# Slot attention on Trainium2: adding the weighted parts of the scores on VectorE before one transpose per batch

## The diff under test

VectorE now multiplies the base and carried parts first, into PT, and the four levels after them, packed, into a new buffer PL. It then adds the carried part to the base part in place, and the four levels one after the other to the right halves of their blocks, each add waiting for the one before. TensorE transposes the one sum that results, once for each batch, where it transposed five or six products for each batch.

```diff
--- before.py
+++ after.py
@@ -362,7 +362,8 @@
         Xend = ph.sb("Xend", [P, 2, B, D])
         AL = ph.sb("AL", [P, NL, B, HALF])
         AB = ph.sb("AB", [P, B, P])
-        PT = ph.sb("PT", [P, NX + 1, B, P])
+        PT = ph.sb("PT", [P, 2, B, P])
+        PL = ph.sb("PL", [P, NL, B, HALF])
         negmax = ph.sb("negmax", [P, B])
         bias = ph.sb("bias", [P, B])
         a = ph.sb("a", [P, B, D])
@@ -386,7 +387,7 @@
             "taps_in taps_halved taps_set g_floored ones_set zeros_set half3_set o_out "
             "pe_wk pe_vA pe_z pe_S pe_rows pe_aT pe_St pe_XR pe_P pe_SkT pe_O pe_proj pe_ss "
             "act_w act_kv act_z act_a act_XB act_XR act_Sk act_O act_piece act_tap act_tanh act_sq "
-            "dve_A dve_prod dve_max dve_bias dve_aF dve_PM dve_KV dve_conv dve_silu dve_ss dve_g1 "
+            "dve_part dve_sum dve_A dve_max dve_bias dve_aF dve_PM dve_KV dve_conv dve_silu dve_ss dve_g1 "
             "pool_c pool_n pool_l pool_XT pool_end").split()}
         w_in = [ph.sem(f"w_in{n}") for n in range(2)]
         g_in = [ph.sem(f"g_in{n}") for n in range(2)]
@@ -491,15 +492,12 @@
                 if isinstance(h, int):
                     pieces = min(pieces, NP * H)
                 pe_sums(pe, *early[:4], (0,), pieces)
-            pe.wait_ge(S["dve_prod"], s + 1)
+            pe.wait_ge(S["dve_sum"], NL * (s + 1) + st)
             after(pe, S["act_a"], s)
             if n == 1 and not last_head:
                 after(pe, S["dve_ss"], h + 2)
-            parts = NX + (n > 0)
             for b in range(B):
-                for x in range(parts):
-                    last = nc.tensor.matmul(UR[:, 0, b, :], PT[:, x, b, :], ident, is_transpose=True,
-                                            start=x == 0, stop=x == parts - 1)
+                last = nc.tensor.transpose(UR[:, 0, b, :], PT[:, 0, b, :], ident)
             last.then_inc(S["pe_rows"], 1)
             if early:
                 pe_sums(pe, *early[:4], (1, 2), pieces)
@@ -704,10 +702,20 @@
             e = n % 2
             dve.wait_ge(S["pe_S"], s + 1)
             after(dve, S["pe_rows"], s)
+            k = 1 + (n > 0)
+            added = NL * s + st - (n > 0)
+            nc.vector.tensor_tensor(PT[:, 0:k], UB[:, 0:k], FT[:, e, BP:BP + k], ALU.mult).then_inc(S["dve_part"], 1)
             for x, size in enumerate(LEVELS):
-                last = nc.vector.tensor_tensor(right(PT[:, x], size), together(UL[:, x], size), right(FT[:, e, 1 + x], size), ALU.mult)
-            k = 1 + (n > 0)
-            nc.vector.tensor_tensor(PT[:, NL:NL + k], UB[:, 0:k], FT[:, e, BP:BP + k], ALU.mult).then_inc(S["dve_prod"], 1)
+                last = nc.vector.tensor_tensor(together(PL[:, x], size), together(UL[:, x], size), right(FT[:, e, 1 + x], size), ALU.mult)
+            last.then_inc(S["dve_part"], 1)
+            dve.wait_ge(S["dve_part"], 2 * s + 1)
+            if n > 0:
+                nc.vector.tensor_tensor(PT[:, 0], PT[:, 0], PT[:, 1], ALU.add).then_inc(S["dve_sum"], 1)
+            dve.wait_ge(S["dve_part"], 2 * s + 2)
+            for x, size in enumerate(LEVELS):
+                after(dve, S["dve_sum"], added + (n > 0) + x)
+                last = nc.vector.tensor_tensor(right(PT[:, 0], size), right(PT[:, 0], size), together(PL[:, x], size), ALU.add)
+                last.then_inc(S["dve_sum"], 1)
             if ready:
                 dve_conv(dve, *ready, (1,))
             dve.wait_ge(S["pe_rows"], s + 1)
```

## The program it belongs to

```python
def gsa2_scan(q, k, v, w, g, beta):
    ...
    def step(carry, xs):
        Sk, Sv = carry
        q_t, k_t, v_t, w_t, g_t, b_t = xs
        gt = jnp.exp(g_t)
        bw = b_t[:, :, None] * w_t
        Sk = Sk * gt[:, :, None, :] + k_t[..., :, None] * bw[:, :, None, :]
        Sv = Sv * gt[..., None] + bw[..., None] * v_t[:, :, None, :]
        s = jnp.einsum('bhd,bhdm->bhm', q_t, Sk) * SCALE
        a = jax.nn.softmax(s, axis=-1)
        o_t = jnp.einsum('bhm,bhmd->bhd', a, Sv)
        return ((Sk, Sv), o_t)
```

## The kernel as it stood

| | us |
|---|---|
| median of 3 runs | 2298.43 |
| lowest and highest | 2294.83, 2304.9 |
| span of the profiled execution | 2301.0 |
| TensorE busy in the span | 1962.8 (85%) |
| VectorE busy | 1171.9 (51%) |
| ScalarE busy | 925.8 (40%) |
| GpSimd busy | 394.0 (17%) |

### One profiled run, no edit

The page is one execution under the profiler, slowest core; times in us unless marked ns, Lnnn a source line. Parts: engine busy times, 40 slices in busy tenths (PEclk is TensorE's granted clock), DMA queues, the critical chain, the costliest instruction groups (busy, mean ns, idle before and its releaser), DMA issues. The chain is left out here.

```text
span 2301.0 us, 31647 instructions
## 1 busy us (share of the span) xinstructions
PE 1962.8 (85%) x11112; PEld 1478.1 (64%) x11112; DVE 1171.9 (51%) x2793; ACT 925.8 (40%) x2020; POOL 394.0 (17%) x628
## 2 busy tenths in 40 slices
PE   5158989989988989899899988688889987788998
PEld 2027778777777777777777777255556653675665
DVE  3544666666666666666666653222244431364442
ACT  4534555555555555555555543233322212212121
POOL 0002233233323332332323231000000000000000
PEclk9678999999999999999999998577799997897999
DMA  1510000010010000000000000810000000000000
GB/s 62 147 47 1 28 1 29 29 30 1 28 30 14 15 30 28 2 29 28 30 1 28 19 10 2 234 55 37 0 1 1 0 0 32 1 1 0 1 0 19
DMA packets 75314, 60.54 MB, mean 26 GB/s; under 512 B 9666, under 2 KB 71683, under 8 KB 73731
## 3 DMA queue, kind: packets, MB, share of 16 engines
q1 hardware_dynamic: 75140, 58.33, 8.5%
HBM read 40.50 MB, written 17.83 MB: 25 GB/s over the span
## 5 line engine op out<-in xcount | busy, mean ns | idle before, releaser
L411 PE MATMUL gsa_V<-hT,gsa_weights 128*128 128x512 f32 x512 | 246.5, 626 | 96.1 <-DMA gsa_weights<-in_L_attn_a_Ww 50.2
L667 DVE SCALAR_TENSOR_TENSOR gsa_raw<-gsa_pieceT,gsa_taps,gsa_raw 128x1022 f32<-128x1022 f32 (+2 forms) x192 | 253.7, 1321 | 24.4 <-ACT gsa_raw L557 22.0
L708 DVE TENSOR_TENSOR gsa_PT<-gsa_UL,gsa_FT 128x128 f32<-128x128 f32 x256 | 56.5, 283 | 371.7 <-PE gsa_UB L485 266.5
L1169 PE MATMUL ffn_ps_up<-w_up,ffn_hc 128*128 128x512 f32 x512 | 235.5, 604 | 0.0
L411 PEld LDWEIGHTS gsa_V<-hT,gsa_weights 128*128 128x128 f32 x512 | 96.5, 199 | 211.2 <-issue 204.7
L794 POOL TENSOR_TENSOR gsa_XT<-gsa_FT,gsa_wT 128x128 f32<-128x128 f32 x256 | 224.4, 906 | 0.0
L792 POOL TENSOR_TENSOR gsa_XT<-gsa_FT,gsa_wT 128x256 f32<-128x256 f32 x64 | 46.7, 729 | 861.0 <-ACT gsa_FT L602 861.0
L456 PE MATMUL gsa_V<-const,gsa_g 128*128 128x128 f32 x1280 | 164.9, 276 | 0.0
L1235 ACT ACTIVATE ffn_tg<-ffn_ps_up 128x512 f32<-128x512 f32 x64 | 38.3, 598 | 297.2 <-PE ffn_ps_up L1169 297.2
L1169 PEld LDWEIGHTS ffn_ps_up<-w_up,ffn_hc 128*128 128x128 f32 x512 | 93.8, 193 | 99.6 <-issue 99.6
L456 PEld LDWEIGHTS gsa_V<-const,gsa_g 128*128 128x128 f32 x1280 | 154.4, 193 | 0.0
(11 more groups left out here) (247 smaller groups left out, 3792.6 us busy)
## 6 DMA issues: line engine op xcount, KB each, us to landing
g_scratch<-decay_g SPq DMA_DIRECT2D x16, 512.0 KB, 3.0
gsa_g<-g_scratch SPq DMA_DIRECT2D x16, 512.0 KB, 4.2
o_scratch<-gsa_o SPq DMA_DIRECT2D x16, 512.0 KB, 3.1
gate_o<-o_scratch SPq DMA_DIRECT2D x8, 1024.0 KB, 4.8
gsa_weights<-in_L_attn_a_Wq SPq DMA_DIRECT2D x16, 128.0 KB, 2.7
gsa_weights<-in_L_attn_a_Wk SPq DMA_DIRECT2D x16, 128.0 KB, 2.7
gsa_weights<-in_L_attn_a_Wv SPq DMA_DIRECT2D x16, 128.0 KB, 2.7
gsa_weights<-in_L_attn_a_Ww SPq DMA_DIRECT2D x16, 128.0 KB, 2.8
```

The source lines that it names most:

```text
L411: last = nc.tensor.matmul(Vproj[:, x * T:(x + 1) * T], weights[:, hp, names.index(order[p]), k, :], hT[:, k, x * T:(x + 1) * T], start=k = ...
L667: nc.vector.scalar_tensor_tensor(raw[:, :, back:T], pieceT[:, :, 0:T - back], taps[:, hp, j, KW - 1 - back:KW - back], raw[:, :, back:T], ...
L708: last = nc.vector.tensor_tensor(right(PT[:, x], size), together(UL[:, x], size), right(FT[:, e, 1 + x], size), ALU.mult)
L1169: last = nc.tensor.matmul(ps_up[:, q % 2, c * EQ // 2:(c + 1) * EQ // 2, :], hc[:, par, k], W["up"][:, k, q * EQ + c * EQ // 2:q * EQ + (c ...
```

## A guess before measuring

The loop that hands work round the engines, not TensorE's throughput, was taken to bound the steps. 43 us in 48 steps plus 10 in 16 first steps gave +53 us: 2350 us, range 2322 to 2375.

## Measured

The edit cost 3.6% of the run time.

| | before | after |
|---|---|---|
| median, us | 2301.66 (4 runs) | 2389.3 (4 runs) |
| span of the profiled execution, us | 2301.0 | 2389.7 |

The ratio is 1.036 (95% interval 1.034 to 1.039): the change made the kernel slower by about 87 us, against the +53 us forecast, and outside the range.

The account below looks back on a forecast made before the run.

Parts of the forecast that it names:

- That TensorE, 85% busy, does not set the step, and that a later maximum lengthens it in full: 64 slot-attention steps, 19.74 us mid-run: TensorE is one link of a loop; a delay ahead of the maximum lengthens the step.
- The adds: On VectorE ahead of the maximum: one add of 0.42 us, four of 0.28, 0.04 between them, about 1.65 us.
- The convolution's first tap, 1.27 us on VectorE, exposed behind the adds: VectorE before the maximum: the 1.27 us tap, hidden behind the transposes with 0.63 us to spare, still runs after the adds.
- The sum for the loop: Maximum about 2.8 us after the products instead of 1.83: +0.9 us in 48 steps, +0.65 in 16, +53 us.
- The granted clock: TensorE's two new pauses may cost granted clock; no term in the sum, only a reason for the range to 2375 us.

## Looking back

### Why the direction was right and the size too small

The change made the kernel slower, 2389.3 us against 2301.66, where 2350 us and a range of 2322 to 2375 had been forecast. The main cause: it takes ten transposes, 1.2 us in all, off TensorE in a step, of which only 0.72 us a step had been on the path, and puts five adds on VectorE, each waiting for the one before, which are all on it, 1.63 us a step. That is +0.91 us in a step of 19.74 us, and 51.6 us over 60 of the 64 steps. A second cost came with it: TensorE's clock was granted at half (1.2 GHz) more often, for 123 us instead of 27 in those steps. What the steps took beyond their undisturbed lengths, called the excess here, rose with it by 30 us. About 7 us more lie outside these steps and are not explained.

- **That TensorE, 85% busy, does not set the step, and that a later maximum lengthens it in full: right.** With the adds left out, the transposes removed brought 19.74 us down to 19.02, not to the 18.6 us or less that a step bound by TensorE's throughput would have had with the 1.2 us of transposes gone; and in the kernel after TensorE still waits 0.95 us at the end of the step for GpSimd's products with the next decay factors, as before.
- **The adds: right.** Forecast 0.42 us for the wide one and 0.28 us for each narrow one, with 0.04 us between them, 1.65 us together, though these terms add up to 1.70; the trace has 0.416 and 0.292 us, 1.71 us from the start of the first add to the end of the last, and 1.63 us from the end of the products, as the first add starts 0.08 us before it. The Trainium skill (VectorE: DVE Perf Modes, section "The DRAIN you can't avoid") reports a chain of eight copies that took as long with a semaphore after each as with one at the end. Here each add also waits for the semaphore of the one before, and that was not free: four such adds took 1.27 us, four products of the same shape with no wait between them 0.87 us. The adds read both inputs from SBUF and the products one from PSUM, and what of the 0.40 us is the wait was not told apart.
- **The convolution's first tap, 1.27 us on VectorE, exposed behind the adds: right.** It had been hidden beside the twelve transposes with 0.63 us to spare. With the tap moved behind the maximum, the maximum came 0.57 us sooner after the score matmuls.
- **The sum for the loop: right.** Forecast +0.9 us in 48 steps and +0.65 us in 16, +53 us. Measured at full granted clock: 19.74 to 20.65 us in two of a head's four steps, from the score matmuls to the maximum 3.35 to 4.26 us, and in a head's first step 3.12 to about 3.83.
- **The granted clock: the step that failed.** The prediction named TensorE's new pauses as something that "may cost granted clock", gave it no term in the sum, and left it inside a range that ended at 2375. It cost 30 us (excess over undisturbed steps 11.1 us before, 40.9 after), and with it the time left the range. The reason given for it was wrong as well. With both new pauses (1.22 us ahead of the transposes of the sum, 0.42 us ahead of those of the exp) filled by idle transposes the kernel took 2393.8 us and kept 45.8 us of excess. With the new pauses left open it took 2356.7 us when two thin stretches that the old kernel has as well were made thick instead: two waits of about 1 us in a head's last step, filled with idle transposes, and 16 products of one column in a head's first step, made 128 columns wide. Then the excess was 9.7 us and the granted clock stayed at 1.00. The kernel before with the same filling took 2296.0 us on the same chip, so that 60.7 us are left between the two, 50.6 of them in the undisturbed steps, against the 53 us forecast for the loop alone.

So the clock falls where the kernel before was thin already: in a head's last step, behind the 1.14 us in which TensorE waits for VectorE's products of the exp and the decay factors, and in a head's first step, behind 16 products of one column. The Trainium skill (TensorE: Matmul & The Clock Gate, "Part 1: The HAM clock gate") puts it that activity releases a throttle which is otherwise on, and knows the same two levels; by that rule, the traces agree: with the waits filled and the one-column products made 128 columns wide, the granted clock was 1.00 from 200 to 1400 us, where it had been 0.94 to 0.97.

What stays open is why these stretches were hit more often after the change, as the change did not touch them. The one pause that it put near them, 0.3 to 0.5 us ahead of the transposes of the exp, is among the two that were filled in the kernel that took 2393.8 us. All the changed loops without that filling lost 36 to 46 us, the shortest (19.02 us a step, adds left out) as much as the longest (20.65 us), so it is not a longer step as such. How often a thin stretch meets a fall may hang on how the steps fall in time against something that the kernel does not set. That is an argument, not shown here. A kernel with the old step and a small change of phase was not tried.

### What to carry to other kernels

An engine's busy share says little where the engines hand the work round: find, in one undisturbed step, what ends last ahead of the next handover. Work moved off TensorE is worth only the part of it that nothing else was hiding, and on VectorE it costs its full length, plus whatever had been hiding behind the old work. In a loop of waits like this one, count on TensorE's clock as well: look for the stretches where TensorE is thin, even where an average clock near 1 says that they are harmless now, since a change of the loop may bring the falls, as each of the changes tried here did, and idle matmuls in these waits, with wider products for the narrow ones, can take them away (here from 3.6% above the kernel before to 2.1%).

### What the runs showed of the hardware that had not been expected

- The granted clock fell to half in a head's first step 5 times in 15 heads before the change and 8 times after it. Before the change the timeline shows TensorE there with no pause over 0.1 us since the maximum; 0.7 to 2.1 us ahead of each fall end 16 products of one column, 1.84 us together. With these products streaming 128 columns and the waits of the last step filled, no fall began in the first step of any of these 15 heads, in either kernel. The two fillings were made together, so what each did is not told apart.
- GpSimd waits for VectorE's convolution taps, and not for its work as such. Shortest, median and longest of GpSimd's products of 128 and of 256 columns in the kernel after, and of those of 256 columns with the tap moved to where they start (ns):

```profile
L802 POOL TENSOR_TENSOR gsa_XT<-gsa_FT,gsa_wT x256: 446/457/1517, 178.6 to 1495.7; 128x128 f32<-128x128 f32 x128
L800 POOL TENSOR_TENSOR gsa_XT<-gsa_FT,gsa_wT x64: 722/726/730, 177.9 to 1493.8; 128x256 f32<-128x256 f32 x64
L800 POOL TENSOR_TENSOR gsa_XT<-gsa_FT,gsa_wT x64: 726/936/968, 177.3 to 1469.1; 128x256 f32<-128x256 f32 x64
```

  All 118 products of 128 columns that started while a tap ran took 1.42 to 1.52 us. The other 138 took 0.45 to 0.46 us: beside VectorE's other operations, beside an idle VectorE, and when a tap started during them. It is the same before the change, and the mean of about 905 ns hides the two kinds. With the tap moved, the 256-column product took 925 ns on average instead of 726, and more than half of what the earlier maximum had won (0.31 of 0.57 us) was lost again. The tap reads two tensors from SBUF; the other operations that ran there read at most one from SBUF and one from PSUM. Whether that is the reason was not tested. TensorE waits about 1 us for these products at the end of a step, so taps placed away from them might shorten it; that was not tried.
